# Attention value products at every second step, normalisation three steps behind the sums, transposed maxima and latents in the large PSUM units

## The chip, the cores and the metric

One core of a Trainium2 chip. The metric is the device time of one launch in microseconds (us), smaller is better.

## What is computed

A two-layer vision tower in float32 over 4 images of 257 tokens (256 patches and a class token), width 256, 16 heads of width 16. Cut to what matters:

```
h = layernorm(patches @ W_tok) * gamma;  h = [cls, h]
# layer 0
xn = layernorm(h)
q, k, v = xn @ wq.T, xn @ wk_a.T @ wk_b.T, xn @ wv_a.T @ wv_b.T      # k, v over a latent of width 64
scores = q k^T / 4;  attn = softmax(scores);  h = h + (attn @ v) @ wo.T
h = h + sigmoid(xr @ W_r) * (square(relu(xk @ W_k)) @ W_v)           # token-shifted feed-forward
# layer 1: linear attention with exponential features, then 8 routed experts (top 2) and a shared one
```

The change touches the softmax attention of layer 0.

## The kernel before

**Tiles.** Tokens are padded to 258 columns and cut in three chunks of 86. float32 products outside attention are three products of split operands (lines 536 to 538). PSUM is four tiles of two banks, `unit0` to `unit3`.

**One timetable.** `timetable()` gives every step of the work a due time, `walk()` yields the steps in the order of these times, and every engine and the SP queue write their instructions in that one order. The numbers are in the dictionary `AT`. Each engine runs its own list strictly in order, and semaphores tie the lists together.

**Attention.** It is worked in 8 blocks `i` (4 images, two sets of 8 heads), each of 12 steps. In a step of block `i`:

- `p1` (line 632): two matmuls give the scores of one chunk of queries for two heads. VectorE reduces them to row maxima, `mx` (line 1211).
- `p2` (line 649), 18 steps behind: two matmuls give the transposed scores with the maximum already taken off (it rides in two extra rows of the stacked query operand). ScalarE turns them into exponentials, `P` (line 955).
- Once per block, after the 12th `p1` and the first of the next block, `mT` (line 640): TensorE transposes `mx`, VectorE writes the negated maxima in two parts, `nm` (lines 1217 and 1218), and SP copies them to the stacked operand.
- `pv` (line 659): every six steps of `p2` fill one half of `P`, a group `g` of four heads. Its value products come in three parts, one per chunk of keys, each of four matmuls (eight in the trace) that lie side by side in the array and accumulate in one half unit. A column of ones in the values gives the sums of the softmax.
- After the third part VectorE copies the sums (`den`, line 1223), ScalarE takes logarithm and exponential (`dln`, `rec`, lines 900 and 902), GpSimd multiplies (`dre`, line 1090). Then, at the step `pvn`, VectorE refines the reciprocal and scales the product (`dre`, `of`, lines 1230 and 1233). At `osplit` ScalarE and GpSimd split the result (`oh`, `ol`) for the output product `wo`.

Between these stand the work that other images need: token layernorms, q, the latents (`lat`, the 64-wide factors of k and v, split by VectorE at lines 1137 and 1138), k and v, `wo`, and from step 86.5 on the feed-forward.

**PSUM rings.** Steps take PSUM in turn from two rings. The large ring is units 0 to 2 as whole units; a step may write its unit once the step three places ahead of it in the ring has been read out. The small ring is the two halves of unit 3, two places. Which ring a step uses is set by the set `SMALL` (line 181): before, latents, transposed maxima, value products, and two steps of the expert gate. A `pv` takes its half unit at its first part and gives it back at `pvn`.

Times are in steps. For group `g` of block `i`, with a lag of 18:

```
            yield 12 * i + n, ("p1", i, n)
            yield 12 * i + n + lag + 0.1, ("p2", i, n)
        ...
            at = 12 * i + 6 * g + lag
            for t in range(NC):
                yield at + AT[f"pv{t}"], ("pv", i, g, t)
            yield at + AT["norm"], ("pvn", i, g)
```

Of the kernel before, what the change touches and what calls it, by code (L numbers as in the profile page):

```python
# [70 lines left out]
for _name, _n in (("gamma", D), ("bv", D), ("bo", D), ("gate_b", NE), ("before", NE * NE)):  # L71
# [19 lines left out]


# [1 line left out]

# [1 line left out]

# [66 lines left out]
def walk():  # L163

    for _, step in sorted(timetable(), key=lambda entry: entry[0]):
        yield step
    for b in range(B):
        for e in range(NE + 1):
            yield ("expert", b, e)
            if b == 0 and e + 4 <= NE:  # L170
                yield ("split", 10 + e)
# [6 lines left out]
V_NO = {s: n for n, s in enumerate(s for s in walk() if s[0] in V_STEPS and s in LAST)}  # L178
A_NO = {s: n for n, s in enumerate(s for s in walk() if s[0] in A_STEPS)}

SMALL = {"lat", "mT", "pv", "gate", "cwT"}
RINGS = ([s for s in walk() if s[0] in V_STEPS | A_STEPS and s[0] not in SMALL],
         [s[0:3] for s in walk() if s[0] in SMALL and (s[0] != "pv" or s[3] == 0)])
RING_NO = {s: (ring, n) for ring in range(2) for n, s in enumerate(RINGS[ring])}
# [1307 lines left out]
```

## Time and profile before

| | us |
|---|---|
| median of three runs | 585.41 (581.89 to 592.14) |
| the profiled execution | 580.13 |
| its span, first to last instruction | 578.3 |
| TensorE (PE) busy | 465.0 (80%) |
| VectorE (DVE) busy | 334.8 (58%) |
| ScalarE (ACT) busy | 231.0 (40%) |
| GpSimd (POOL) busy | 138.9 (24%) |
| granted TensorE clock, mean | 0.838 |

The profile has a row per group of instructions, a table of the span in 40 slices of 14.5 us, a list of waits, and a timeline. In the timeline a row is its start, its length, the engine, the line and what is written and read; in brackets stands the idle time of the engine ahead of it and what ended that. Matmul lengths are modelled and overlap, so the distance between starts says what a matmul costs. PEclk is the share of 2.4 GHz that was granted: 1.0 is 2.4 GHz and 0.5 is 1.2 GHz. The first `p1` lies at 58 us and the last at 216 us, the first `pv` at 91 us and the last at about 266 us; the experts fill the span from 420 us.

### The profile page before, as it was taken

What the parts mean: (1) busy time and instruction counts of PE and PEld (TensorE: products, weight loads), DVE (VectorE), ACT (ScalarE), POOL (GpSimd) and SP (SyncE); (2) the same over time, 40 slices, a digit from 0 to 9 for tenths busy, and PEclk for the clock granted to TensorE, in tenths of its full rate; (3) what the DMA queues carried; (4) which work ended last, traced back from release to release, by engine and by line L of the source; (5) the groups of instructions that cost most, each with busy time, mean ns of one, the idle gap of its engine ahead of it and who ended that gap; (6) DMA issues with size and microseconds to landing.
All of it is one profiled execution on the core that took longest, in us unless ns stands there. A gap on an engine that the chain in (4) does not pass through costs nothing.

```text
span 578.3 us, 8469 instructions
## 1 busy us (share of the span) xinstructions
PE 465.0 (80%) x3252; PEld 387.8 (67%) x3252; DVE 334.8 (58%) x669; ACT 231.0 (40%) x453; POOL 138.9 (24%) x221
## 2 busy tenths in 40 slices
PE   4376488888988989687499998353899999999996
PEld 3255365465555547365499877342889999999996
DVE  5732756646565573635443645756596566556664
ACT  0322246564364464665467665331441111121111
POOL 9721502122125211312420341311570000000000
PEclk9767579788598568686799988665999999999999
DMA  8336312241231410000100011101130000000000
GB/s 223 95 101 121 91 39 82 50 93 39 58 58 45 97 55 2 1 0 2 34 22 2 1 59 52 52 4 54 56 110 1 19 2 1 18 1 2 20 1 19
DMA packets 11101, 25.78 MB, mean 45 GB/s; under 512 B 1338, under 2 KB 8026, under 8 KB 10282
## 3 DMA queue, kind: packets, MB, share of 16 engines
q1 hardware_dynamic: 11060, 25.23, 16.9%
q8 instruction: 26, 0.43, 0.3%
q14 instruction: 15, 0.12, 0.1%
HBM read 19.73 MB, written 5.28 MB: 43 GB/s over the span
## 4 chain that ended last, share of the span: by engine, by line
PE 43%; DVE 14%; ACT 4%; issue 3%; POOL 0%; DVEq 0%; ACTq 0%
PE unit L536 13%; PE unit L538 12%; PE unit L537 12%; DVE st L1129 2%; DVE ehh L1137 1%; PE unit L739 1%; PE unit L563 1%; ACT xn L870 1%; DVE xm L1254 1%; DVE ehl L1138 1%; DVE X L1242 1%; DVE gq L1349 1%; DVE gt L1351 1%; DVE X L1288 1%; DVE sig L1285 1%
## 5 line engine op out<-in xcount | busy, mean ns | idle before, releaser
L1211 DVE TENSOR_REDUCE mx<-unit 86x2 f32<-86x514 f32 x96 | 63.7, 686 | 34.6 <-PE unit L632 34.0
L1027 ACT ACTIVATE es<-unit,cst 128x258 f32<-128x258 f32 x72 | 30.3, 473 | 121.2 <-PE unit L538 121.1
L536 PE MATMUL unit<-XMh,We 128*128 128x258 f32 x256 | 72.5, 283 | 0.7 <-ACT es L1027 0.7
L537 PE MATMUL unit<-XMl,We 128*128 128x258 f32 x256 | 72.2, 282 | 0.0
L538 PE MATMUL unit<-XMh,We 128*128 128x258 f32 x256 | 72.1, 282 | 0.0
L955 ACT ACTIVATE P<-unit 86x516 f32<-86x516 f32 x96 | 55.0, 588 | 31.1 <-PE unit L649 31.0
L632 PE MATMUL unit<-Kst,Qst 128*86 128x258 f32 x192 | 53.6, 379 | 12.3 <-DVE mx L1211 4.9
L649 PE MATMUL unit<-Qst,Kst 128*86 128x258 f32 x192 | 51.1, 359 | 12.6 <-DVE mx L1211 8.7
L632 PEld LDWEIGHTS unit<-Kst,Qst 128*86 128x86 f32 x192 | 30.0, 200 | 40.3 <-ACT P L955 14.6
L1370 DVE SCALAR_TENSOR_TENSOR eg<-unit,cst,es 128x258 f32<-128x258 f32 x64 | 28.1, 481 | 47.8 <-PE unit L538 47.4
L536 PEld LDWEIGHTS unit<-XMh,We 128*128 128x128 f32 x256 | 48.2, 188 | 0.9 <-issue 0.9
L537 PEld LDWEIGHTS unit<-XMl,We 128*128 128x128 f32 x256 | 48.5, 189 | 0.0
L538 PEld LDWEIGHTS unit<-XMh,We 128*128 128x128 f32 x256 | 48.4, 189 | 0.0
L649 PEld LDWEIGHTS unit<-Qst,Kst 128*86 128x86 f32 x192 | 31.7, 199 | 23.3 <-DVE mx L1211 13.7
L659 PE MATMUL unit<-P,Vt 86*32 86x258 f32 (+1 forms) x384 | 40.7, 510 | 2.4 <-DVE of L1233 1.8
L536 PE MATMUL unit<-ehh,We 128*128 128x258 f32 x128 | 36.7, 287 | 5.1 <-DVE ehl L1138 5.1
L856 ACT ACTIVATE lnv<-mv,eps 86x3 f32<-86x3 f32 x20 | 5.9, 296 | 76.1 <-DVE mv L1132 76.1
L563 PE MATMUL unit<-cst,xn 86*128 86x86 f32 x96 | 13.3, 290 | 28.5 <-ACT xn L870 24.6
L537 PE MATMUL unit<-ehl,We 128*128 128x258 f32 x128 | 36.1, 282 | 0.0
L538 PE MATMUL unit<-ehh,We 128*128 128x258 f32 x128 | 36.1, 282 | 0.0
L1076 POOL TENSOR_TENSOR We<-stage,We 128x1536 fp32r<-128x1536 f32 x8 | 28.9, 3618 | 29.5 <-ACT We L852 29.5
L563 PEld LDWEIGHTS unit<-cst,xn 86*128 86x128 f32 x96 | 10.7, 175 | 31.7 <-ACT xn L870 21.4
(237 smaller groups left out, 1174.3 us busy)
## 6 DMA issues: line engine op xcount, KB each, us to landing
stage<-experts SPq DMA_DIRECT2D x9, 768.0 KB, 4.2
qk_scratch<-qh SPq DMA_DIRECT2D x8, 258.0 KB, 2.7
qk_scratch<-ql SPq DMA_DIRECT2D x8, 258.0 KB, 2.7
Qst<-qk_scratch SPq DMA_DIRECT2D x8, 258.0 KB
Kst<-qk_scratch SPq DMA_DIRECT2D x8, 258.0 KB
stage<-weights SPq DMA_DIRECT2D x3, 512.0 KB, 3.6
xps<-patches SPq DMA_DIRECT2D x4, 338.6 KB, 9.8
Qst<-qk_scratch SPq DMA_DIRECT2D x8, 129.0 KB
```

The source lines that it names most:

```text
L536: pe.matmul(dst, lh, rh, start=first, stop=False)
L537: pe.matmul(dst, lh, rl, start=False, stop=False)
L538: return pe.matmul(dst, ll, rh, start=False, stop=last)
L563: ins = pe.transpose(u[:, c, tok(t)], src[:, t, 128 * c:128 * c + 128], cc("ident")[0:TC, 0:TC])
L632: ins = pe.matmul(u[0:TC, j, 0:TP], Qst[i % 3][:, h, tok(n // 4)], Kst[i % 3][:, h, :], start=True, stop=True)
L649: ins = pe.matmul(u[0:TC, j, 0:TP], Kst[i % 3][:, h, tok(t)], Qst[i % 3][:, h, :], start=True, stop=True)
L659: ins = pe.matmul(u[32 * j:32 * j + 32, 0, 0:TP], Vt[b % 2][0:kn, t, 8 * (i % 2) + 4 * g + j, :], P[0:kn, g, 4 * t + j, :], start=t == 0, ...
L955: act.activation(P[:, g, k:k + 2, :], u[0:TC, :, 0:TP], ACT.Exp, scale=HD ** -0.5).then_inc(a_free, 1)
L1027: ins = act.activation(es[:, n % 2, m], UP_A[:, m, 0:TP], ACT.Silu, bias=cst[:, a:a + 1])
L1076: pool.tensor_tensor(lo, stage[:, p % 2, 0:n], hi[:, 0:n].bitcast(F32), ALU.subtract).then_inc(w_lo, 1)
L1211: dve.tensor_reduce(mx[:, i % 2, n // 4, a:a + 2], u[0:TC, :, 0:T], AX, ALU.max).then_inc(v_free, 1)
L1370: ins = dve.scalar_tensor_tensor(g[:, m], UP_B[:, m, 0:TP], cst[:, a:a + 1], es[:, n % 2, m], ALU.add, ALU.mult)
```

## The change

It is five numbers of the timetable and two names in a set. The product parts of a group stand at 4.2, 6.2 and 8.2 steps, before at 5.2, 6.7 and 7.2; `pvn` and `osplit` at 11.15, before at 9.55. Latents and transposed maxima take a unit of the large ring. No instruction is added or removed.

```diff
--- before.py
+++ after.py
@@ -90,7 +90,7 @@
     "ln0": -8.0, "xt0": -7.0, "q": -5.0, "qs": -4.9, "lat": -3.25, "k": -2.0, "ks": -1.9, "v": 21.0,
 
 
-    "mT": 12.05, "LAG": 18.0, "pv0": 5.2, "pv1": 6.7, "pv2": 7.2, "norm": 9.55,
+    "mT": 12.05, "LAG": 18.0, "pv0": 4.2, "pv1": 6.2, "pv2": 8.2, "norm": 11.15,
 
     "wo": 31.9,
 
@@ -178,7 +178,7 @@
 V_NO = {s: n for n, s in enumerate(s for s in walk() if s[0] in V_STEPS and s in LAST)}
 A_NO = {s: n for n, s in enumerate(s for s in walk() if s[0] in A_STEPS)}
 
-SMALL = {"lat", "mT", "pv", "gate", "cwT"}
+SMALL = {"pv", "gate", "cwT"}
 RINGS = ([s for s in walk() if s[0] in V_STEPS | A_STEPS and s[0] not in SMALL],
          [s[0:3] for s in walk() if s[0] in SMALL and (s[0] != "pv" or s[3] == 0)])
 RING_NO = {s: (ring, n) for ring in range(2) for n, s in enumerate(RINGS[ring])}
```

TensorE's list at the transposed maxima of the fifth block, in the middle of the stage. L632 is a `p1`, L640 the transpose, L649 a `p2`, L659 one part of `pv`. Before, from a group's first part on:

```order
L659 MATMUL unit<-P,Vt 32x258 x4
L632 MATMUL unit<-Kst,Qst 86x258 x2
L640 MATMUL unit<-cst,mx 8x86 x3
L649 MATMUL unit<-Qst,Kst 86x258 x2
L659 MATMUL unit<-P,Vt 32x258 x4
L632 MATMUL unit<-Kst,Qst 86x258 x2
L649 MATMUL unit<-Qst,Kst 86x258 x2
L659 MATMUL unit<-P,Vt 32x258 x4
L632 MATMUL unit<-Kst,Qst 86x258 x2
L649 MATMUL unit<-Qst,Kst 86x258 x2
L632 MATMUL unit<-Kst,Qst 86x258 x2
L649 MATMUL unit<-Qst,Kst 86x258 x2
```

And now, the same piece:

```order
L659 MATMUL unit<-P,Vt 32x258 x4
L632 MATMUL unit<-Kst,Qst 86x258 x2
L649 MATMUL unit<-Qst,Kst 86x258 x2
L632 MATMUL unit<-Kst,Qst 86x258 x2
L640 MATMUL unit<-cst,mx 8x86 x3
L649 MATMUL unit<-Qst,Kst 86x258 x2
L659 MATMUL unit<-P,Vt 32x258 x4
L632 MATMUL unit<-Kst,Qst 86x258 x2
L649 MATMUL unit<-Qst,Kst 86x258 x2
L632 MATMUL unit<-Kst,Qst 86x258 x2
L649 MATMUL unit<-Qst,Kst 86x258 x2
L659 MATMUL unit<-P,Vt 32x258 x4
```

Before, one step stood between the three parts of a group, and four steps (the last two rows here are the second of them) followed the third part; now two steps stand between any two parts. The transpose stays where it was among the `p1` and `p2`.

VectorE's list over the same piece: L1211 is a maximum, L1223 the copy of the sums, L1230 and L1233 the normalisation at `pvn`, L1217 and L1218 the transposed maxima. Before:

```order
L1211 TENSOR_REDUCE mx<-unit 86x2 x4
L1223 STREAM_SHUFFLE den<-unit 128x258
L1211 TENSOR_REDUCE mx<-unit 86x2 x2
L1230 SCALAR_TENSOR_TENSOR dre<-dre,rec 128x258
L1233 SCALAR_TENSOR_TENSOR of<-unit,dre 128x258
L1211 TENSOR_REDUCE mx<-unit 86x2 x3
L1217 TENSOR_SCALAR nm<-unit 8x258
L1218 SCALAR_TENSOR_TENSOR nm<-unit,nm 8x258
```

And now:

```order
L1211 TENSOR_REDUCE mx<-unit 86x2 x3
L1223 STREAM_SHUFFLE den<-unit 128x258
L1211 TENSOR_REDUCE mx<-unit 86x2 x3
L1230 SCALAR_TENSOR_TENSOR dre<-dre,rec 128x258
L1233 SCALAR_TENSOR_TENSOR of<-unit,dre 128x258
L1211 TENSOR_REDUCE mx<-unit 86x2
L1217 TENSOR_SCALAR nm<-unit 8x258
L1218 SCALAR_TENSOR_TENSOR nm<-unit,nm 8x258
```

Between the copy of the sums and the normalisation stood two maxima, and now stand three; the transposed maxima stand one maximum behind the normalisation, where there were three.

## Rows read from the trace of the kernel before

**Rows 1.** The page: span; busy time by engine; the granted clock in 40 slices.

```profile
span 578.3 us, 8469 instructions
...
PE 465.0 (80%) x3252; PEld 387.8 (67%) x3252; DVE 334.8 (58%) x669; ACT 231.0 (40%) x453; POOL 138.9 (24%) x221
...
PEclk9767579788598568686799988665999999999999
```

**Rows 2.** Busy time by stretch (stretch, length, busy per engine, PEclk, DMA share, GB/s).

```profile
99.07:106.58 7.51, 5.77 (x50) 3.26 (x49) 5.18 (x11) 4.59 (x9) 1.48 (x3) 1.00 0.63 110
143.98:153.98 10.00, 9.62 (x50) 5.37 (x49) 5.35 (x10) 4.71 (x9) 1.46 (x2) 0.50 0.43 83
...
91.00:217.00 126.00, 108.53 (x721) 67.19 (x720) 77.20 (x157) 68.40 (x136) 32.12 (x44) 0.75 0.28 62
```

**Rows 3.** Timeline, fast clock, products adjoining (start, length, engine, line, operation, [idle before <-releaser]).

```profile
99.07 0.64 PE L659 MATMUL unit<-P,Vt 86*32 86x258 f32 x8
...
99.64 0.47 PE L632 MATMUL unit<-Kst,Qst 128*86 128x258 f32 x2
...
99.95 0.41 PE L649 MATMUL unit<-Qst,Kst 128*86 128x258 f32 x2
100.15 0.69 DVE L1211 TENSOR_REDUCE mx<-unit 86x2 f32<-86x514 f32 x1 [0.93 <-PE unit L632]
...
100.28 0.64 PE L659 MATMUL unit<-P,Vt 86*32 86x258 f32 x8
```

**Rows 4.** Timeline, fast clock, from the sums' copy to the steps without products.

```profile
102.21 0.46 DVE L1223 STREAM_SHUFFLE den<-unit 128x258 f32<-128x258 f32 x1
...
103.74 0.73 POOL L1090 TENSOR_TENSOR dre<-den,rec 128x258 f32<-128x258 f32 x1 [4.58 <-ACT rec L902]
...
104.51 0.43 DVE L1230 SCALAR_TENSOR_TENSOR dre<-dre,rec 128x258 f32<-128x258 f32 x1 [0.65 <-POOL dre L1090]
...
105.43 1.29 DVE L1211 TENSOR_REDUCE mx<-unit 86x2 f32<-86x514 f32 x2
...
106.18 0.47 PE L649 MATMUL unit<-Qst,Kst 128*86 128x258 f32 x2 [1.02 <-DVE mx L1211]
```

**Rows 5.** Timeline, slow clock, matmuls of steps with and without a product.

```profile
146.09 1.09 PE L659 MATMUL unit<-P,Vt 86*32 86x258 f32 x8
...
147.11 0.73 PE L632 MATMUL unit<-Kst,Qst 128*86 128x258 f32 x2
...
147.64 0.63 PE L649 MATMUL unit<-Qst,Kst 128*86 128x258 f32 x2
...
148.20 1.09 PE L659 MATMUL unit<-P,Vt 85*32 85x258 f32 x8
...
149.74 0.63 PE L649 MATMUL unit<-Qst,Kst 128*86 128x258 f32 x2
...
150.17 0.63 PE L632 MATMUL unit<-Kst,Qst 128*86 128x258 f32 x2
```

**Rows 6.** Timeline, the transposed maxima: VectorE's two operations.

```profile
156.37 0.41 DVE L1217 TENSOR_SCALAR nm<-unit 8x258 fp32r<-8x258 f32 x1
...
156.81 0.41 DVE L1218 SCALAR_TENSOR_TENSOR nm<-unit,nm 8x258 fp32r<-8x258 f32 x1
```

**Rows 7.** Waits of VectorE from 86 to 242 us (total, times, longest).

```profile
DVE mx L1211 <- PE unit L632: 33.3, 38, 2.9
```

**Rows 8.** Busy time by stretch, attention cut where the granted clock changed (columns as rows 2).

```profile
89.00:107.00 18.00, 14.34 (x121) 8.51 (x121) 12.94 (x25) 11.12 (x23) 4.21 (x5) 1.00 0.39 91
107.00:121.00 14.00, 11.98 (x70) 7.18 (x65) 7.12 (x14) 7.06 (x14) 1.46 (x2) 0.51 0.04 9
...
141.50:158.00 16.50, 15.91 (x83) 8.87 (x82) 9.08 (x18) 7.40 (x14) 3.29 (x9) 0.50 0.26 50
...
182.50:203.00 20.50, 19.25 (x100) 10.71 (x99) 11.09 (x22) 10.60 (x21) 8.03 (x11) 0.50 0.36 74
...
207.00:219.50 12.50, 11.61 (x58) 7.18 (x58) 8.93 (x18) 7.23 (x12) 1.70 (x2) 0.50 0.01 2
```

## Prediction

> **What bounds the kernel now.** I read the page first. PE is busy 80% of a span of 578.3 us. The row of its clock in 40 slices is 9 or more at the end, where the experts run, and swings between 5 and 9 tenths from slice 7 to slice 15 [rows 1]. That is attention, the only stage the change touches. It runs both score products from 91 to 217 us, 126 us for 12 groups of six steps, or 10.5 us a group, at a mean granted clock of 0.75 [rows 2].
>
> Then I read two groups that hold no other image's work. At the full clock a group takes 7.51 us, in which PE is busy 5.77, DVE 5.18 and ACT 4.59; at the half clock it takes 10.00 us, and PE is busy 9.62 [rows 2]. No engine fills the fast group, so I read its timeline for what waits where. Near the value products PE sets the pace: from the first part to the next matmul 0.57 us (99.07 to 99.64), then 0.31 and 0.33 for `p1` and `p2`, 1.21 us a step, and DVE has been idle 0.93 us when its maximum starts [rows 3]. Behind the third part it is the reverse. DVE copies the sums at 102.21, GpSimd's product ends at 104.47, DVE has waited 0.65 us for it, and only 0.92 us later, with `dre` and `of` behind it, does it start the next maximum, at 105.43; PE has been idle 1.02 us when it goes on [rows 4]. So the group is first PE-bound, with DVE idle, and then DVE-bound, with PE idle: DVE waits for `p1` 33.3 us in all, 38 times [rows 7].
>
> **The change, part by part.**
>
> *Products at every second step.* Instructions are the same, so only waits count. At the full clock two steps with one part now form a loop. From a `p1` to its maximum 0.51 us (99.64 to 100.15) [rows 3]; from the start of that maximum to the `p2` that takes its unit 0.75 (105.43 to 106.18) [rows 4]; from that `p2` to the part 0.33 and from the part to the next `p1` 0.57 [rows 3]. Sum 2.16 us for two steps, 6.48 for six. PE's own work, 5.77 by its busy time, and DVE's, 5.18, both fit.
>
> At the half clock a step with a part costs 2.11 us (146.09 to 148.20), of which the scores take 0.53 + 0.56 = 1.09; where they run back to back, `p2` to `p1` is 0.43 (149.74 to 150.17), so a step without a part costs between 0.86 and 1.09 [rows 5]. Two steps make 2.97 to 3.20, six 8.9 to 9.6. From 10.00 us this saves 0.4 to 1.1; I take 0.8, nearer to the dense bound, because PE has work queued in every step.
>
> *Normalisation three steps behind the sums.* The path from the sums' copy to the end of GpSimd's product is 2.26 us (102.21 to 104.47) [rows 4]. Three maxima of 0.65 us and the PE-bound gaps between them take more than 3 us at the new pace of 1.08 us a step, so the wait of 0.65 us goes. `dre` and `of` (0.92 us with their gaps) fall into DVE's free time of a pair, 2.16 less two maxima, 0.87; that leaves 0.05, and I allow 0.1. The fast group comes to 6.6 us, from 7.51: 0.9 saved. Queued behind `pvn` on DVE are the next maximum and, through it, `p2`; ScalarE's `osplit` waits for `of` as it does now, and `wo` stands 2.75 steps behind the last `pvn`, where it had 4.35. From `of` it needs ScalarE's copy and a GpSimd product of the kind in [rows 4], 0.73, under 1.5 us together, so I cost it at nothing; without that cover it would cost about 1 us for each of four `wo`.
>
> *Transposed maxima in the large units.* Now DVE runs, in a row: maximum, `dre`, `of`, maximum, and the two operations on the transposed rows, 0.44 + 0.41 us from start to start and to the end [rows 6]. A `p2` must wait for the second, because it is the third step behind `mT` in the ring. The DVE sequence is 0.65 + 0.92 + 0.65 + 0.85 = 3.07 us, PE's work in the same place (two `p1`, three `p2`, the transpose, a part) some 2.5. So PE waits about 0.6 us once a block. Below: nothing, since DVE has to do these two operations in either kernel; above: 0.85, both exposed. I take 0.4 a block, 0.2 a group. At the half clock PE is the later one, and it costs nothing.
>
> *Latents in the large units.* Two of the four stand ahead of attention, between products of PE, and k has to wait for the latents anyway. Two lie inside it, where a unit is held for two DVE operations on 258 columns (0.43 each by the like row of `dre` [rows 4]), behind which a `p1` may wait. Between nothing and 0.9 us each; I take 0.5, so 1 us in all.
>
> *The sum.* Per group 0.9 - 0.2 = 0.7 at the full clock, 0.8 at the half clock. Of the 12 groups, four hold q, k, v or `wo`, whose products keep PE busy wherever the parts stand; I count these at half. 10 x 0.75 = 7.5 us. The four groups behind 217 us have no `p1`; there only the wait of 0.65 for GpSimd can go, about half of the time: 1.3, say 1.5 us. Less 1 for the latents: 8 us.
>
> *The clock.* Attention spends 61 of its 126 us at the half clock: 107 to 121, 141.5 to 158, 182.5 to 203 and from 207 on, each at 0.50 or 0.51 [rows 8]. Ahead of the fall at 107 stand 18 us at 1.00 in which PE is busy 14.34 of 18, and right ahead of it the thin steps [rows 4]. A group costs 8.9 to 9.6 at the half clock and 6.6 at the full one, so each one that stays fast gives 2.3 to 3.0 us. With even steps PE's busy share of a clean fast group rises from 5.77/7.51 = 77% to 5.77/6.6 = 87%, and no thin stretch is left. Only the falls at 107 and 207 stand in clean attention; the other two follow layernorm and output work of DVE. I count half of the first as kept, 7 us of slow time or 0.75 group, twice: 1.5 groups x 2.6 = 4 us. The bounds are 0 and all 24 us of both stretches, 2.6 groups or 7 us; in the other direction see the third rival.
>
> The Trainium skill ("TensorE: Matmul & The Clock Gate", "A second HAM failure mode: psum-queue depth-cycling") says that a PE that idles briefly between groups of matmuls as it cycles through PSUM makes the clock swing between its two levels. The trace agrees as far as it can: a PE wait of 1.02 us in the ring [rows 4], and four half-clock stretches [rows 8]. It speaks against the transposed maxima in the large ring, which add such a wait, and for the even steps, which remove longer ones.
>
> Total 8 + 4 = 12 to 13 us off the profiled execution's 580.1: 567.5. The median of the three runs is 585.4, 1.009 of that execution, so the forecast is 567.5 x 1.009 = 572.5, about 572.
>
> **Rivals.**
>
> *Structure only, the clock as it was.* 580.1 - 8 = 572, times 1.009: 577. For it: the granted clock falls behind layernorm work that is not touched. Against it: the fall at 107 has no such cause.
>
> *The steps gain, and other waits take it.* Attention is a timetable in which layernorm chains, SP's stack loads and weight splits stand at fixed steps. Faster steps bring the `xn` transposes and the stack loads forward in step but not in time, and PE or DVE waits there instead. For it: the average group costs 10.5 us where clean ones cost 7.5 and 10.0 [rows 2], so much is not step work. If three quarters of the gain goes this way, 585.4 - 3 = 582.
>
> *The ring starves PE, and the clock drops: slower.* The place is `mT`, once in 12 steps: normalisation now stands right ahead of it on DVE, a `p2` waits for both, and PE idles. If that wait reaches about 1.5 us at each block, so that the clock falls there and does not come back within the block, the 65 us that are fast now become slow: 65/7.51 = 8.7 groups at 9.1 instead of 7.51 is +14, less 0.8 for each of the 3 to 6 slow groups, about +10: 595. It decides from a wait that is twice the 0.6 us that I find. Against it: DVE's order allows no longer wait at the full clock, and at the half clock PE is later than DVE.
>
> **How the numbers follow.** The forecast has 0.50, structure only 0.27, gain taken by other waits 0.14, slower 0.09. A median that moves by over 2% (573.7 or 597.1) is about what a measurement of this kernel can tell from no change. The forecast case reaches from 560 to 579 (0.4 us a group instead of 0.8, no clock gain, at one end; all 7 us of clock, and a third half-clock stretch shortened, at the other). So faster by over 2% has about 0.48: most of the forecast case, and a little of the second. Slower by over 2% has 0.06, two thirds of the last rival; the rest, 0.46, is within 2%. The range takes in the first three cases and leaves out the last: 558 to 586.
>
> **What would show it.** In the profile of the changed kernel: clean fast groups of 6.5 to 6.8 us and half-clock groups of 8.9 to 9.6; no row in which `dre` on DVE waits for GpSimd; waits of DVE for `p1` down from 33.3 to 20 us or less, and in shorter pieces; a wait of the `p2` behind `mT` of about 0.6 us; mean granted clock in attention above 0.75. The prediction is wrong if clean groups are no shorter (then DVE's or PE's pace is not what I read), or if they are, and the stage from 91 us to the last maximum takes as long as before (then other waits took it), or if the clock is lower.

## The result and the profile after

The changed kernel takes 589.64 us (median of 20 runs), the kernel before 582.34 us (20 runs). The ratio is 1.010 (1.007 to 1.013), by the medians 1.0125: slower by about 1%, 7 us. The forecast was 572, with a range of 558 to 586, so the time lies above the range and on the other side of no change. Runs of one kernel here differ by some 2%, with the granted clock; every ratio leaves out runs that lie over 1.5% above the fastest, and where this makes it differ by 0.002 or more from the ratio of the medians, the text gives both.

The page of the kernel after, the lines that answer to [rows 1]:

```profile
span 586.4 us, 8463 instructions
...
PE 467.5 (80%) x3252; PEld 390.3 (67%) x3252; DVE 335.1 (57%) x669; ACT 231.8 (40%) x453; POOL 140.0 (24%) x221
...
PEclk9767589879858558796769999765899999999999
```

The work is the same: each engine has as many instructions as before. The profiled execution is 8.1 us longer in its span. Now busy time by stretch, columns as in [rows 2]: a clean fast group, attention as a whole, then the stretches between the changes of the granted clock.

```profile
98.62:105.36 6.74, 5.98 (x50) 3.26 (x49) 5.17 (x11) 4.59 (x10) 1.47 (x2) 1.00 0.62 105
91.00:217.00 126.00, 107.52 (x715) 67.46 (x717) 74.70 (x151) 67.71 (x131) 30.91 (x42) 0.77 0.29 62
126.00:156.00 30.00, 23.81 (x197) 16.09 (x193) 19.18 (x42) 15.35 (x33) 7.38 (x15) 1.00 0.26 63
156.00:173.00 17.00, 16.72 (x83) 10.51 (x87) 8.52 (x17) 8.59 (x18) 2.19 (x3) 0.50 0.29 50
```

The first row is what the change was forecast to do: a group of six steps in 6.74 us, where it took 7.51. The second says that it came to nothing. In the same 126 us PE does 715 matmuls where it did 721, and VectorE 151 operations where it did 157. The last maximum of the stage starts at 221.9 us, where it started at 217.0. The last two rows show the clock going from full to half at 156 us and staying there for 17 us.

So two questions: what eats the gain inside attention, and where the other 7 us come from. The second is answered by the timeline at the end of attention. First the kernel before, from the copy of the last group's sums to the addition of the attention output to `X` (image 3):

```profile
267.82 0.44 DVE L1223 STREAM_SHUFFLE den<-unit 128x258 f32<-128x258 f32 x1
...
270.11 0.43 DVE L1230 SCALAR_TENSOR_TENSOR dre<-dre,rec 128x258 f32<-128x258 f32 x1 [1.85 <-POOL dre L1090]
...
273.02 0.28 PE L536 MATMUL unit<-Woh,oh 128*86 128x256 f32 x1
...
273.29 0.70 DVE L1268 TENSOR_SCALAR kr<-unit 128x516 f32<-128x516 f32 x1 [2.29 <-PE unit L538]
...
277.44 0.95 DVE L1242 TENSOR_TENSOR X<-X,unit 86x768 f32<-86x768 f32 x1 [1.19 <-PE unit L538]
```

And the kernel after, the same place:

```profile
270.07 0.45 DVE L1223 STREAM_SHUFFLE den<-unit 128x258 f32<-128x258 f32 x1
...
276.34 0.69 DVE L1268 TENSOR_SCALAR kr<-unit 128x516 f32<-128x516 f32 x1 [5.83 <-PE unit L538]
277.07 0.69 DVE L1271 TENSOR_TENSOR ka<-kr 128x516 f32<-128x516 f32 x1
277.69 0.42 DVE L1230 SCALAR_TENSOR_TENSOR dre<-dre,rec 128x258 f32<-128x258 f32 x1
...
279.10 0.79 POOL L1100 TENSOR_TENSOR ol<-of,oh 128x258 fp32r<-128x258 f32 x1 [6.76 <-ACT oh L962]
...
279.94 0.51 PE L536 MATMUL unit<-Woh,oh 128*86 128x256 f32 x1 [3.64 <-POOL ol L1100]
...
287.00 0.95 DVE L1242 TENSOR_TENSOR X<-X,unit 86x768 f32<-86x768 f32 x1 [7.70 <-PE unit L538]
```

The last group's `pvn` has no steps of attention around it any more; what stands near it in the timetable is the feed-forward of another image (`fk`, the operations `kr` and `ka`). Moved by 1.6 steps, it falls behind that image's `kr` and `ka` on VectorE, and `kr` waits for products of PE. `dre` is ready to run when GpSimd ends at about 272.3 us, and starts at 277.69. PE then waits 3.64 us for `ol`, and when it goes on its `wo` matmuls run at half the clock: they take 0.42 us where they took 0.28. From the copy of the sums to `X` it is now 16.9 us (287.00 - 270.07), before 9.6 (277.44 - 267.82). That is 7.3 us more. The sums of the last group come 2.25 us later, where the forecast would have had them some 8 to 12 us earlier, so `X` is 9.6 us late, of which 8.1 are left at the end.

For the first question, the waits of PE, from 86 to 285 us (total, times, longest). Of these two rows the kernel before has only the first, with 0.6 us in one wait:

```profile
PE unit L632 <- DMA Kst<-qk_scratch: 3.9, 3, 1.7
...
PE unit L649 <- DVE nm L1218: 0.8, 3, 0.3
```

And the timeline around the first of the three, SyncE's queue and PE:

```profile
99.93 0.62 SPq L478 DMA_DIRECT2D Qst<-Qst  x1
...
101.50 0.88 SPq L483 DMA_DIRECT2D Kst<-qk_scratch  x2
...
107.83 0.49 PE L632 MATMUL unit<-Kst,Qst 128*86 128x258 f32 x2 [1.20 <-DMA Kst<-qk_scratch]
...
109.11 1.09 PE L659 MATMUL unit<-P,Vt 86*32 86x258 f32 x8
...
154.03 0.47 PE L632 MATMUL unit<-Kst,Qst 128*86 128x258 f32 x2 [1.67 <-DMA Kst<-qk_scratch]
```

And the one wait for a reload in the kernel before:

```profile
196.80 0.73 PE L632 MATMUL unit<-Kst,Qst 128*86 128x258 f32 x2 [0.59 <-DMA Kst<-qk_scratch]
```

A stack buffer is loaded again when the last `p2` that read it is done (`stk`, a tenth of a step behind `p2(i-3, 11)`), and `p1(i, 0)` needs it 6.9 steps later. From the first issue to that `p1` it takes 7.9 us (99.93 to 107.83). The steps have become faster than that, 6.9 x 6.74 / 6 = 7.75 us, and PE waits at three of the five reloads. Two of these waits stand shortly ahead of a fall of the clock: the product parts take 0.64 us at 98.62 and 100.90, and 1.09 at 109.11; and the stretch at the full clock ends at 156, two us behind the wait at 154.03. The third, of 0.99 us, lies in a half-clock stretch. The Trainium skill ("TensorE: Matmul & The Clock Gate", "HAM oscillation — how this bites in real kernels") describes this pattern, a PE that waits for a load in each round of a loop and takes up its work again at the lower clock. The trace agrees only in part. There are waits for a load, 1.20 and 1.67 us long, and falls near them, but behind the second PE first goes on at the full clock for two us. And in the kernel before the clock falls at 107 [rows 8] as well, where PE waits for no load. So that the waits bring the falls is not shown by these two places.

### The profile page after: what moved, and what is told of

The parts are those of the page before. It is cut to its first block, busy times and chain, and to the rows that moved or that the text cites. A ratio compares the mean times of both kernels' runs of the same rounds, so it can differ in the third digit from the quotient of the medians.

```text
span 586.4 us, 8463 instructions
## 1 busy us (share of the span) xinstructions
PE 467.5 (80%) x3252; PEld 390.3 (67%) x3252; DVE 335.1 (57%) x669; ACT 231.8 (40%) x453; POOL 140.0 (24%) x221
## 4 chain that ended last, share of the span: by engine, by line
PE 43%; DVE 14%; ACT 4%; issue 2%; POOL 0%; DVEq 0%; ACTq 0%
PE unit L536 12%; PE unit L537 12%; PE unit L538 12%; DVE st L1129 1%; DVE ehh L1137 1%; PE unit L563 1%; ACT xn L870 1%; DVE ehl L1138 1%; PE unit L649 1%; DVE xm L1254 1%; PE unit L659 1%; DVE gq L1349 1%; DVE gt L1351 1%; DVE X L1288 1%; DVE sig L1285 1%
## 5 line engine op out<-in xcount | busy, mean ns | idle before, releaser
L1211 DVE TENSOR_REDUCE mx<-unit 86x2 f32<-86x514 f32 x96 | 64.3, 686 | 38.9 <-PE unit L632 38.1
L632 PE MATMUL unit<-Kst,Qst 128*86 128x258 f32 x192 | 52.0, 372 | 15.5 <-DVE mx L1211 5.3
L649 PE MATMUL unit<-Qst,Kst 128*86 128x258 f32 x192 | 50.8, 357 | 15.2 <-DVE mx L1211 6.5
L632 PEld LDWEIGHTS unit<-Kst,Qst 128*86 128x86 f32 x192 | 30.9, 200 | 39.2 <-ACT P L955 10.8
L649 PEld LDWEIGHTS unit<-Qst,Kst 128*86 128x86 f32 x192 | 30.6, 195 | 29.0 <-DVE mx L1211 12.3
L659 PE MATMUL unit<-P,Vt 86*32 86x258 f32 (+1 forms) x384 | 39.5, 492 | 0.4 <-ACT P L955 0.4
```

Of the source, the lines that this page charges most:

```text
L632: ins = pe.matmul(u[0:TC, j, 0:TP], Qst[i % 3][:, h, tok(n // 4)], Kst[i % 3][:, h, :], start=True, stop=True)
L649: ins = pe.matmul(u[0:TC, j, 0:TP], Kst[i % 3][:, h, tok(t)], Qst[i % 3][:, h, :], start=True, stop=True)
L659: ins = pe.matmul(u[32 * j:32 * j + 32, 0, 0:TP], Vt[b % 2][0:kn, t, 8 * (i % 2) + 4 * g + j, :], P[0:kn, g, 4 * t + j, :], start=t == 0, ...
L1211: dve.tensor_reduce(mx[:, i % 2, n // 4, a:a + 2], u[0:TC, :, 0:T], AX, ALU.max).then_inc(v_free, 1)
```

## The experiments

Every kernel was timed against the kernel before on the same chip. The medians of before in the four sets of comparisons were 583.2, 582.4, 582.0 and 582.6 us. Line numbers in the rows of an experiment can lie a few lines below those of the two kernels.

### The last normalisation, put back and moved alone

In the changed kernel, only the last group is normalised where it was:

```diff
-            yield at + AT["norm"], ("pvn", i, g)
-            yield at + AT["norm"], ("osplit", i, g)
+            norm = 9.55 if (i, g) == (2 * B - 1, 1) else AT["norm"]
+            yield at + norm, ("pvn", i, g)
+            yield at + norm, ("osplit", i, g)
```

> The changed kernel with only the last group's normalisation (block 7, second group) at its old place, 9.55 steps instead of 11.15, ahead of the feed-forward products of image 2. Theory A, the end of attention: in the changed kernel VectorE reaches this normalisation only behind kr and ka, the split of the heads ends at 279.9 us, PE waits 3.6 us and the output product wo of image 3 then runs at the half clock; X of image 3 comes 9.6 us later than before, of which 7.3 us arise behind the last copy of the sums. If A holds, the wait of wo for ol goes, and the time is 6 to 7 us under the changed kernel: 582 to 584 us, ratio to the kernel before 1.00. Theory B, the ring: transposed maxima and latents in the large units slow the attention stage itself; then it stays at 588 to 590, ratio 1.01.

Measured: 582.89 us, ratio 0.997 (0.993 to 1.002), by the medians 0.9995.

The kernel before, with only the last group's normalisation moved to 11.15 (the same lines, `11.15 if (i, g) == (2 * B - 1, 1) else AT["norm"]`):

> The kernel before with only the last group's normalisation moved to where the change puts it, 11.15 steps. Theory A: this alone costs most of what the whole change costs, 5 to 7 us, 588 to 589 us, ratio 1.01, with a PE wait for ol ahead of wo of 3 to 4 us. Theory B: no difference beyond 1 us, 582 to 583.

Measured: 589.51 us, ratio 1.012 (1.008 to 1.016), as much as the whole change costs. VectorE and PE of this kernel in the tail:

```profile
277.28 0.69 DVE L1269 TENSOR_SCALAR kr<-unit 128x516 f32<-128x516 f32 x1 [4.95 <-PE unit L539]
...
278.62 0.42 DVE L1231 SCALAR_TENSOR_TENSOR dre<-dre,rec 128x258 f32<-128x258 f32 x1
...
286.91 0.95 DVE L1243 TENSOR_TENSOR X<-X,unit 86x768 f32<-86x768 f32 x1 [6.67 <-PE unit L539]
```

`kr` stands ahead of `dre`, as in the kernel after; and where it was put back, the same operation waits for GpSimd alone:

```profile
277.59 0.43 DVE L1231 SCALAR_TENSOR_TENSOR dre<-dre,rec 128x258 f32<-128x258 f32 x1 [1.85 <-POOL dre L1091]
...
281.35 0.28 PE L537 MATMUL unit<-Woh,oh 128*86 128x256 f32 x1
...
285.77 0.95 DVE L1243 TENSOR_TENSOR X<-X,unit 86x768 f32<-86x768 f32 x1 [1.33 <-PE unit L539]
```

The last group's normalisation, moved by 1.6 steps and so behind `kr` and `ka`, costs 6 to 7 us in either kernel. So the cause of the slower time is shown in both directions. What is left of the change without it is no change, which still contradicts the forecast.

### The large ring alone

```diff
-SMALL = {"lat", "mT", "pv", "gate", "cwT"}
+SMALL = {"pv", "gate", "cwT"}
```

> The kernel before, its timetable unchanged, with only the transposed maxima and the latents moved to the large units. Theory B: 587 to 589 us, most of the loss. Theory A and the prediction's own term (0 to 0.85 us a block, 1 us for the latents): 1 to 4 us slower than before, 583 to 586.

Measured: 582.91 us, ratio 1.000 (0.997 to 1.003). The transposed maxima and the latents in the large ring cost nothing that can be measured. Of the 1 to 4 us that were expected most lies outside the interval, which ends at 2 us.

### Even parts with the normalisation early

The changed kernel with the normalisation of all groups where it was:

```diff
-    "mT": 12.05, "LAG": 18.0, "pv0": 4.2, "pv1": 6.2, "pv2": 8.2, "norm": 11.15,
+    "mT": 12.05, "LAG": 18.0, "pv0": 4.2, "pv1": 6.2, "pv2": 8.2, "norm": 9.55,
```

> The changed kernel with all normalisations at their old 9.55 steps, 1.35 steps behind the third part instead of 2.95; products stay at every second step, ring as changed. The wait of VectorE for GpSimd's product (0.65 us in a clean fast group before) should come back and be longer, about 1 to 1.5 us a group, while the end of attention is as before. Theory A: the two nearly cancel or the end wins, 583 to 588. If the later normalisation is worth nothing, 582 to 584 like the first kernel of this call. Theory B: 588 to 592.

Measured: 594.97 us, ratio 1.019 (1.015 to 1.024). That missed: it was expected to be near 583 to 588. The waits of VectorE, 86 to 285 us:

```profile
DVE dre L1230 <- POOL dre L1090: 13.5, 11, 1.8
```

Before, the same row reads 5.2 us in 5 waits, and in the changed kernel there is none. With the third part at 8.2 instead of 7.2 the sums come a step later, and a normalisation at 9.55 then stands before GpSimd's product is there. In the first clean fast group, from one copy of the sums to the next, this kernel takes 7.97 us, longer than before:

```profile
99.14:107.11 7.97, 5.97 (x49) 3.27 (x50) 5.19 (x12) 4.71 (x9) 1.47 (x2) 1.00 0.27 61
```

So even parts need the late normalisation.

### The late normalisation without the even parts

The first kernel of this section (last group back, large ring, all other normalisations at 11.15) with the parts where they were:

```diff
-    "mT": 12.05, "LAG": 18.0, "pv0": 4.2, "pv1": 6.2, "pv2": 8.2, "norm": 11.15,
+    "mT": 12.05, "LAG": 18.0, "pv0": 5.2, "pv1": 6.7, "pv2": 7.2, "norm": 11.15,
```

> The changed kernel with the last normalisation at its old place and the product parts back at 5.2, 6.7 and 7.2 steps: what is left of the change is the late normalisation and the large ring. If the even spacing is worth what the prediction says (about half of 0.9 us a fast group, and 0.8 a slow one), this is 4 to 6 us slower than the even kernel: 587 to 589. If the spacing is worth nothing in sum, 582 to 584.

Measured: 576.37 us, ratio 0.990 (0.987 to 0.993), faster than either range that was expected. So the late normalisation gives 1%, 6 us, and putting the parts at every second step takes it away again: 582.89 against 576.37. Its trace says more. Here is a clean fast group of this kernel, from first part to first part, and below it a half-clock one with old parts and late normalisation (from the kernel with `LAG` 17 further down), from one copy of the sums to the next:

```profile
102.05:108.82 6.77, 5.76 (x49) 3.25 (x48) 5.08 (x11) 4.64 (x9) 1.47 (x2) 1.00 0.70 122
...
153.71:163.23 9.52, 9.52 (x49) 5.36 (x50) 5.34 (x12) 4.82 (x9) 1.47 (x2) 0.50 0.45 75
```

The even kernel needs 6.74 us for the first and 9.62 for the second (158.80 to 168.42 in the kernel after). So the shorter group comes from the late normalisation, and hardly from the parts; with the large ring alone it takes 7.50 us. The first clean fast group, from one copy of the sums to the next:

| | normalisation at 9.55 | at 11.15 |
|---|---|---|
| old parts | 7.49 us | 6.79 us |
| even parts | 7.97 us | 6.74 us |

The even parts are worth 0.05 us a group at the full clock, and nothing at the half clock.

### No reloads of the stacks

To see whether the loads take it, the stacks of blocks 3 to 7 are not loaded. This kernel leaves out work that the result needs: the products of these blocks read old data from the buffers, and the loads' traffic is gone with their waits.

```diff
         def load_stacks(i):
             b, c, s = i // 2, i % 2, i % 3
             if i >= 3:
+                return
...
-                    pe.wait_ge(s_stk[i % 3], 64 * (i // 3 + 1) + 16 * (i // 3))
+                    pe.wait_ge(s_stk[i % 3], 64)
```

> The changed kernel with the last normalisation at its old place, and without the reloads of the stacked q and k from block 3 on (blocks 3 to 7 then score with old data; all matmuls and all other work are as before). Theory C, the stack loads: a block's load starts when the block three earlier is done and p1 needs it 6.9 steps later, so faster steps run into it; PE's waits for the load of Kst (1.2, 1.7 and 1.0 us in the changed kernel) and what follows from them are where the gain went. Then this kernel is 4 to 8 us under the first kernel of the previous call (582.9), 575 to 579, while the same cut from the kernel before saves under 2 us. Theory D: the saving per step is real only in stretches without other work, and is lost elsewhere; then both cuts save the same, 0 to 2 us.

Measured, in the changed kernel with the last normalisation back: 570.72 us, ratio 0.980 (0.976 to 0.984), 4 us below the 575 to 579 that were expected.

> The kernel before without the reloads of the stacked q and k from block 3 on (the same work left out). Theories C and D: 0 to 2 us under the kernel before, 581 to 583, because at its pace the loads land in time but for one wait of 0.6 us.

Measured, the same cut from the kernel before: 582.81 us, ratio 0.998 (0.994 to 1.001), by the medians 1.001.

The loads cost the kernel before nothing and the even one 12 us (582.89 less 570.72). The waits of PE for them are 2.3 us in two waits in that kernel; the rest has to be sought elsewhere, and the clock differs. Busy time by stretch, first of the even kernel with the reloads, then three rows without them:

```profile
91.00:217.00 126.00, 112.02 (x699) 70.03 (x698) 71.81 (x144) 65.64 (x128) 30.16 (x41) 0.71 0.29 65
...
91.00:217.00 126.00, 104.63 (x786) 67.24 (x786) 80.41 (x163) 74.37 (x143) 32.39 (x44) 0.91 0.10 31
...
126.00:156.00 30.00, 24.61 (x203) 16.16 (x202) 20.07 (x41) 16.02 (x34) 7.07 (x14) 1.00 0.09 29
156.00:179.00 23.00, 18.78 (x152) 12.80 (x152) 14.81 (x33) 12.64 (x27) 7.47 (x11) 1.00 0.08 25
```

In the 126 us PE does 786 matmuls instead of 699, at a mean clock of 0.91 instead of 0.71, and from 125 to 179 the clock stays full. The two rows are from single executions: without reloads one of 569.57 us with a mean clock of 0.883 over the span, with them one of 584.93 with 0.833. Over the runs, time and clock go together: with reloads the even kernel took 575.5, 576.4 and 580.7 us in its runs at a mean clock of 0.859 to 0.861, and the one without them took 573.9 in its run at 0.858. At a like clock 2 to 7 of the 12 us are left.

### One more step for the loads

`LAG` is the distance in steps from a block's `p1` to its `p2`. The reload hangs on a `p2`, so with 17 instead of 18 it starts a step earlier against the `p1` that needs it: 7.9 steps instead of 6.9. This is a complete kernel.

```diff
-    "mT": 12.05, "LAG": 18.0, "pv0": 4.2, "pv1": 6.2, "pv2": 8.2, "norm": 11.15,
+    "mT": 12.05, "LAG": 17.0, "pv0": 4.2, "pv1": 6.2, "pv2": 8.2, "norm": 11.15,
```

> The changed kernel with the last normalisation at its old place and a lag of 17 steps instead of 18 between the two passes. The load of a stack then starts one step earlier before p1 needs it (7.9 steps instead of 6.9), but the transposed maxima have one step less to arrive. Theory C: waits for the load of Kst under 1 us in sum, 574 to 579. Otherwise 582 or more. This shifts other work against the steps too, so a slower result alone would not refute theory C; the waits tell.

Measured, with the last normalisation back: 573.63 us, by the medians 0.986; the ratio of 0.976 (0.969 to 0.982) rests on three of its six runs, from 566 to 570 us at a mean granted clock of 0.88, and the other three lie near 578, at 0.85. By either it is faster than both kernels. PE has no wait for a reload left. The traffic of the loads is still there, 62 GB/s as in the kernel after, so for the traffic as such at most the 3 us down to the 570.72 without loads are left. Busy time by stretch of the profiled execution, which is the fastest of the six:

```profile
91.00:217.00 126.00, 109.70 (x801) 70.86 (x800) 81.35 (x162) 73.18 (x141) 32.70 (x44) 0.88 0.28 62
...
119.00:173.00 54.00, 46.47 (x379) 30.27 (x377) 35.91 (x77) 31.08 (x65) 16.41 (x28) 1.00 0.27 61
```

Three controls tell whether it is the loads. The kernel before with `LAG` 17:

```diff
-    "mT": 12.05, "LAG": 18.0, "pv0": 5.2, "pv1": 6.7, "pv2": 7.2, "norm": 9.55,
+    "mT": 12.05, "LAG": 17.0, "pv0": 5.2, "pv1": 6.7, "pv2": 7.2, "norm": 9.55,
```

> The control for the lag: the kernel before with a lag of 17 steps and nothing else. Theory C: its pace leaves the stack loads in time already (the cut of the reloads saved nothing in it), so it stays within 2 us of the kernel before, 580 to 585. If it gains as the even kernel did (573.6), the lag helps for another reason and theory C has no support from that run.

Measured: 583.17 us, ratio 1.001 (0.998 to 1.005). The old parts with the late normalisation and `LAG` 17:

> Old places of the parts, late normalisation, large ring, last normalisation back, lag 17. Same kernel with lag 18: 576.4. Theory C: the old places already leave the load enough time, so the lag adds little, 574 to 577, and the even kernel with lag 17 (573.6) is as fast or up to 3 us faster: the even spacing pays only once the loads are out of its way.

Measured: 574.55 us, ratio 0.989 (0.984 to 0.993), by the medians 0.986. And the even kernel with `LAG` 17, without reloads:

> The even kernel with lag 17 (573.6) without the reloads of the stacks from block 3 on. Theory C: a lag of 17 has taken the loads out of the way, so leaving them out saves at most 2 us more, 571 to 574. If it falls well under that, to 567 or less, the loads still hold the even kernel at lag 17.

Measured: 575.88 us, by the medians 0.988; the ratio of 0.977 (0.973 to 0.981) rests on five of its twelve runs. By the median it misses the 571 to 574 that were expected.

`LAG` 17 by itself is worth nothing (1.001), and little with the old parts (574.6 against 576.4 us, 0.989 against 0.990). It is worth 1.6 to 2.2% (573.6 against 582.9 us, 0.976 against 0.997) only where the parts are even, and there taking the loads away gives nothing more (575.9 against 573.6 us, 0.977 against 0.976). With one step more the loads no longer decide. What the even parts add over the old ones at `LAG` 17 is less sure: 0.976 against 0.989 by the ratios, but by the medians 573.6 against 574.6, nothing.

The last of these kernels also speaks against a simple account of the clock. It has no reload to wait for, and its profiled execution (578.03 us) runs at the full clock up to 136 us and then at the half clock for 34 us:

```profile
137.00:171.00 34.00, 33.48 (x170) 19.70 (x170) 18.82 (x37) 17.56 (x37) 6.49 (x14) 0.50 0.01 1
```

PE has one wait of 1.71 us right ahead of it, for a maximum of VectorE. The even kernel with `LAG` 17 and reloads has a wait of the same length for the same thing, and runs on at the full clock for 37 us (the stretch to 173 above). The two rows, with loads and without:

```profile
135.92 0.47 PE L650 MATMUL unit<-Qst,Kst 128*86 128x258 f32 x2 [1.71 <-DVE mx L1212]
...
137.45 0.73 PE L651 MATMUL unit<-Qst,Kst 128*86 128x258 f32 x2 [1.71 <-DVE mx L1213]
```

So a wait of this length can stand ahead of a fall or not, and taking the load waits away does not by itself keep the clock.

### K's load on ScalarE's queue

In the first kernel of this section, ScalarE issues the two loads of `Kst` at the step `stk`, beside SyncE's for `Qst`:

```diff
+            elif kind == "stk" and step[1] >= 3:
+                i = step[1]
+                act.wait_ge(a_full, A_NO["p2", i - 3, 11] + 1)
+                act.wait_ge(s_scr[1], 32 * (i // 2 + 1))
+                for at, part, n in ((0, 0, 1), (HD, 0, 2)):
...
```

> The changed kernel with the last normalisation at its old place and the two loads of k per reloaded stack issued by ScalarE instead of SP, in the same place. SP issues its loads one after the other (about 0.45 us each and 0.6 for the first), so the load of a stack should land about 1 us sooner, for some 0.1 to 0.9 us of ScalarE's time per block. Theory C: the PE waits for Kst (1.2, 1.7, 1.0 us) mostly go and the time falls to 575 to 580. If the traffic is what costs, 582 to 583.

Measured: 583.07 us, ratio 0.998 (0.993 to 1.002), by the medians 1.002, where 575 to 580 was expected. It doesn't tell the theories apart, because the loads did not come sooner: from the first issue to the first `p1` that waits it is 7.8 us (98.57 to 106.40). PE's waits, 86 to 285 us:

```profile
PE unit L635 <- DMA Qst<-qk_scratch: 2.4, 1, 2.4
...
PE unit L635 <- DMA Kst<-qk_scratch: 0.8, 1, 0.8
```

### The parts a step later

Two kernels with equal distances at another place, both with the last normalisation at 9.55: the parts at 5.2, 7.2 and 9.2 with the normalisation at 11.15, and the same with it at 12.15. The first:

```diff
-    "mT": 12.05, "LAG": 18.0, "pv0": 4.2, "pv1": 6.2, "pv2": 8.2, "norm": 11.15,
+    "mT": 12.05, "LAG": 18.0, "pv0": 5.2, "pv1": 7.2, "pv2": 9.2, "norm": 11.15,
```

> The changed kernel with the last normalisation at its old place and the parts still at every second step, but all one step later: 5.2, 7.2 and 9.2. Theory C says that the load of a stack starts at step 5.1 of a group and is needed 6.9 steps later: with parts at 4.2, 6.2, 8.2 three parts lie in between, with these and with the old places four, so p1 asks for the stack later. Then PE's waits for the load of Kst go and the time is at or under that of the kernel with old parts (576.4): 571 to 577. If only leaving the loads out helps (their traffic, not their being late), it stays at 582 to 583.

Measured: 593.49 us, ratio 1.018 (1.013 to 1.023). Missed, it was expected near 571 to 577. VectorE's waits, 86 to 285 us:

```profile
DVE dre L1231 <- POOL dre L1091: 8.2, 8, 2.7
```

PE's waits for `Kst` have all but gone (0.2 us), as the expectation said, and the time is none the better for it. The later sums again run into the normalisation, as with the early one. So it was moved one step too (`"norm": 12.15`):

> The parts one step later (5.2, 7.2, 9.2) as in the run that came to 593.5, but with the normalisation moved along to 12.15, so that it is again 2.95 steps behind the third part; the last one stays at 9.55; lag 18. In that run VectorE waited 8.2 us for GpSimd's product again. If the loss there came from the normalisation only 1.95 steps behind, this is 574 to 582; if moving the parts a step later is bad in itself (for the image-level work that stands at fixed steps), 588 or more.

Measured: 591.64 us, ratio 1.017 (1.012 to 1.022), missed as well (574 to 582 was expected). The wait of VectorE for GpSimd is gone; PE waits for `Kst` for 1.7 us in two waits, and it has another wait, for the product that `wo` needs:

```profile
PE unit L537 <- POOL ol L1101: 3.2, 3, 1.8
```

These 4.9 us explain a part of the 10 to 18 us by which it was missed; the rest stays open.

## Why the prediction was wrong

**The pace of the steps: right in size, credited to the wrong half of the change.** A clean fast group was put at 6.6 us, in 6.5 to 6.8, and takes 6.74. The half-clock group, at 8.9 to 9.6 and taken as 9.2, is 9.5 to 9.6: two steps with one part take 3.18 us (two parts, 1.09 us each, start at 189.86 and 193.04). But the loop of two steps that the working drew up for the even parts is not what shortens the group: with the old parts and the late normalisation it takes 6.77 us, and 9.52 at the half clock.

```profile
189.86 1.09 PE L659 MATMUL unit<-P,Vt 86*32 86x258 f32 x8
...
193.04 1.09 PE L659 MATMUL unit<-P,Vt 85*32 85x258 f32 x8
```

**The late normalisation inside attention: right.** The wait of VectorE for GpSimd is gone from all groups in the middle, and with the old parts (and the large ring) this edit is worth 1%. That the even parts need it was not seen: with the early one they cost 2%.

**"`wo` stands 2.75 steps behind the last `pvn` ... so I cost it at nothing": this step failed.** It holds for a `pvn` with attention around it. For the last group, steps are no measure of time: nothing fills them, and the lists run on with another image's chain. The working gave "under 1.5 us" from `of` to `wo` and took the start of `of` for given; but `pvn` had been moved behind `kr` and `ka`, and `kr` waits 5.83 us for PE. The price is 6 to 7 us (1.012 and 0.997, the two experiments). The same paragraph named what is queued behind `pvn` on VectorE, and never what it is itself queued behind.

**The stack loads: a term left out of the sum, and this step failed too.** The second rival said that faster steps bring the loads forward "in step but not in time" and gave it 0.14, with 582 us. That is where the time came out once the last group is put aside: 582.9. It was to be had from the trace: from the first issue of a reload to the `p1` that needs it the kernel before takes 8 us (99.17 to 107.15, with no wait of PE there; its one wait for a reload, of 0.59 us, is at 196.80), and 6.9 steps at the forecast pace of 1.1 us are 7.6. The window and the pace were both known, and were never put side by side.

**The clock: at most right in direction, wrong in who moves it.** In the profiled executions its mean in attention is 0.75 before and 0.77 after, but 0.71 with the last group put back. "No thin stretch is left" is not so, because the reload waits are new thin places. The forecast had 4 us for fast stretches that are kept. With the loads out of the way the mean clock in attention is 0.91 (no reloads) and 0.88 (`LAG` 17), and the medians are 571 and 574 us, next to the forecast of 572. That nearness is in part luck. These two traces are of executions with a high clock, while the one with both edits shows 0.78 in attention and a median of 576; the forecast had only 4 us from the clock; and it started from 585.4 us, the median of three runs, where 20 runs gave 582.3.

**The ring: if anything, put too high.** 0.2 us a group at the full clock and 1 us for the latents come to some 2 us in its sum; the ring alone measured 1.000 (0.997 to 1.003), an interval that just reaches them. The wait of the `p2` behind `mT`, put at 0.6 us a block, shows as 0.8 us in sum over three. The rival that needed this wait at 1.5 us, and forecast a slower kernel, was right in the sign only: its mechanism is not in the trace.

**What would show it.** VectorE's waits for `p1` were to fall to 20 us. From 86 to 242 us there stands:

```profile
DVE mx L1211 <- PE unit L632: 36.9, 43, 3.7
```

That is more than the 33.3 us of before, and the longest wait has grown from 2.9 to 3.7 us. This was a row by which the forecast could be seen to fail, and the end of the stage was the other: the forecast called itself wrong if clean groups are shorter and the stage to the last maximum is not, and the last maximum comes 4.9 us later (221.9 against 217.0). In the fastest execution of the kernel with `LAG` 17 the row reads 21.9 us in 29 waits.

What is shown: the price of the last normalisation (both directions), that the shorter group comes from the late normalisation, and that the reloads cost the even kernel time and the one before none (both cuts, `LAG` 17 and its controls). What is argued: how they cost it. The waits themselves are 2 to 4 us of 12, and over the runs much of the rest goes with the mean clock. But what moves the clock is open: it falls in the kernel before without a wait for a load, and for 34 us in the kernel that has no reloads at all, and the clock was not held while the waits were varied. Nor is it shown why the even parts, which cost a clean group nothing, are 6.5 us slower than the old ones at `LAG` 18; the old parts were not run without the reloads. A further stack buffer, which would part the two without leaving out loads, wasn't tried. The clock of one kernel also differs between runs, 0.85 and 0.88 at `LAG` 17, without an edit.

## What to carry to other kernels

When a step is moved in a list that several engines follow in order, look at its last instance too: where the pipeline drains, the neighbours in the list are other chains, and a move of one or two places can put a finished chain behind an unfinished one. When a loop is made faster, list what is released at one step and needed at a later one, and set its time beside the steps between at the new pace; what was just hidden is the next wait. When a change has several parts, measure each alone and in pairs, for they do not add up: with the last group put back, even parts, late normalisation and the shorter lag gave 0.976 (0.986 by the medians) as three, even parts and late normalisation 0.997, late normalisation alone 0.990; even parts alone gave 1.019, the lag alone 1.001. One of the parts carried most of the gain. And when executions of one kernel differ in their clock, read the clock of a profiled execution against that of the other runs before it is held up as the kernel's.

## What was not expected of the hardware

The granted clock of two programs that differ only in the reloads went two ways behind the same wait. A wait of PE of 1.71 us for a maximum stands in the middle of a full-clock stretch of 54 us at `LAG` 17 (119 to 173 us), and at the head of a half-clock stretch of 34 us in the kernel that differs from it only in having no reloads (137 to 171 us). Waits for a load of 1.20 and 1.67 us stand shortly ahead of a fall in the kernel after, and the kernel before falls at 107 without one. The clock goes with more time than the waits do: leaving out loads whose waits were 2.3 us in sum made the kernel 12 us faster, and at a like mean clock 2 to 7 of these 12 us are left.

The same loads issued from two queues instead of one did not let `p1` start sooner: one wait of 2.4 us for `Qst` and one of 0.8 for `Kst`, where there had been two for `Kst`, 2.3 us together, and the time was the same (583.1 against 582.9 us).
